# Projections from scaled f16 halves, and zero products ahead of the first attention product, in a one-core block of linear attention and a binary-weight FFN

### Which function is being tuned?

```python
# x: (2, 4096, 256), 16 heads of 16; FFN 512 -> 1024 -> 1024 -> 256 with boolean kernels
def attention(x):
    q, k = relu(x @ Wq.T + bq), relu(x @ Wk.T + bk)
    v = x @ Wv.T + bv
    idx = pi / 2 * arange(1, L + 1) / L                     # position in the sequence
    q_, k_ = [q * sin(idx), q * cos(idx)], [k * sin(idx), k * cos(idx)]   # by head
    kv = sum over the sequence of k_ (x) v
    z = 1 / maximum(q_ . (sum of k_), 1e-4)
    return ((q_ @ kv) * z) @ Wo.T + bo

def ffn(x):
    dense = lambda k, x: x @ where(k, 1.0, -1.0)
    h = relu(s0 * dense(k0, concat(x, -x))) * 2
    h = relu(s1 * dense(k1, h)) * 2
    return s2 * dense(k2, h)

x = x + layernorm(attention(layernorm(x)))
x = x + layernorm(ffn(layernorm(x)))
```

### Which lines change?

Per-row maxima of the weights are taken on DVE, sent through DRAM so that every partition has all of them, and turned into powers of two. With these the weights for k/v, q and o and the bias are scaled and split into f16 halves; the reverse factor is put into the instructions that read the sums. Chunks 0 to 3 still use f32r halves for k/v and q; chunks 4 to 15 use f16, and o does in all chunks. The work between the projections of the first stage is put in another order, and so are the loads of chunks 4, 5 and 6 against `load_rows(0)` and `load_rows(1)`. Eight products of zeros stand between the close of the first sums and the attention product of chunk 0.

```diff
-        wo_hi = sb("wo_hi", [P, KE, E], F32R)
-        wo_lo = sb("wo_lo", [P, KE, E], F32R)
+        wkvs_hi = sb("wkvs_hi", [P, KE, 2 * E], F16)
+        wkvs_lo = sb("wkvs_lo", [P, KE, 2 * E], F16)
+        wqs_hi = sb("wqs_hi", [P, KE, E], F16)
+        wqs_lo = sb("wqs_lo", [P, KE, E], F16)
+        wo_hi = sb("wo_hi", [P, KE, E], F16)
+        wo_lo = sb("wo_lo", [P, KE, E], F16)
...
-        xt_hi = sb("xt_hi", [P, KE, CH], F32R)
-        xt_lo = sb("xt_lo", [P, KE, CH], F32R)
+        xt_hi = sb("xt_hi", [P, KE, CH], F16)
+        xt_lo = sb("xt_lo", [P, KE, CH], F16)
...
-        att_hi = sb("att_hi", [P, KE, CH], F32R)
-        att_lo = sb("att_lo", [P, KE, CH], F32R)
+        att_hi = sb("att_hi", [P, KE, CH], F16)
+        att_lo = sb("att_lo", [P, KE, CH], F16)
...
-            return (att_hi, att_lo) if isinstance(a, int) and a == 1 else (xt_hi, xt_lo)
+            return first_x[a % 2] if full(a) else (xt_hi, xt_lo)
+
+        def full(a):
+
+            return isinstance(a, int) and a < FIRST_HALF
...
             load_x(3)
+            load_x(4)
             load_rows(0, 0)
             load_xr(0)
-            for a in range(4, 6):
-                load_x(a)
+            load_x(5)
+            load_x(6)
             load_rows(1, 1)
-            for a in range(6, NB + 2):
+            for a in range(7, NB + 2):
                 load_x(a)
...
             close_acc()
+            pe.wait_ge(s_kv, NB * T)
+            idle_products(8, ffp[0])
...
+            project(2)
+            act.wait_ge(s_ws, 10)
+            scaled_hi((wkvs_hi, wkv_f, w_up[:, 0:1]), (wqs_hi, wq_f, w_up[:, 2:3]))
+            project(3)
+            scaled_hi((wo_hi, wo_f, w_up[:, 3:4]), (bkv_hl, bkv_row[:], b_up[:]))
+            with act.Fori(FIRST_HALF, NB - 1) as a:
...
+                    nc.vector.scalar_tensor_tensor(out=dst, in0=src, scalar=w_down[:, 0:1], in1=row,
+                                                   op0=ALU.mult, op1=ALU.add).then_inc(s_kv, 1)
...
+            def weight_maxima():
+                nc.vector.tensor_reduce(w_top[:, 0:2], wkv_f.rearrange("p k (s f) -> p s k f", s=2), XY, ALU.max,
+                                        apply_absolute_value=True).then_inc(s_top, 1)
+                for n, w in ((2, wq_f), (3, wo_f)):
+                    nc.vector.tensor_reduce(w_top[:, n:n + 1], w, XY, ALU.max, apply_absolute_value=True
+                                            ).then_inc(s_top, 1)
...
+            def weight_scales():
+
+                dve.wait_ge(s_tops, 16)
+                nc.vector.tensor_reduce(w_max[:], tops.rearrange("p (n c) -> p c n", c=4), X, ALU.max).then_inc(s_ws, 1)
...
+            def scaled_lo(n, dst, src, by, hi):
+                dve.wait_ge(s_wsh, n)
+                nc.vector.scalar_tensor_tensor(out=dst, in0=src, scalar=by, in1=hi, op0=ALU.mult, op1=ALU.subtract
+                                               ).then_inc(s_wsl, 1)
+
+            def scaled_kv_q():
+                scaled_lo(1, wkvs_lo[:], wkv_f, w_up[:, 0:1], wkvs_hi[:])
+                scaled_lo(2, wqs_lo[:], wq_f, w_up[:, 2:3], wqs_hi[:])
...
-            split_w(2)
...
-            parts = {1: lambda: w0_half_part(0), 2: lambda: w0_half_part(1),
-                     3: lambda: (w0_difference(), q_odd(0)), 4: lambda: (w1_part(0), w1_part(1)),
-                     5: lambda: (w1_part(2), w1_part(3)), 6: lambda: (w2_whole(), q_odd(1))}
+            parts = {1: weight_maxima, 2: lambda: (weight_scales(), w0_half_part(0)),
+                     3: lambda: (scaled_kv_q(), w0_half_part(1)), 4: lambda: (w0_difference(), scaled_rest()),
+                     5: lambda: (q_odd(0), w1_part(0)), 6: lambda: (w1_part(1), w1_part(2))}
...
                 bias_kv(a, t, wide)
+                if t == 0:
+                    w1_part(3)
+                    w2_whole()
+                if t == 1:
+                    q_odd(1)
                 relu_k(a, t)
...
-            pool.wait_ge(s_wlo, 3)
+            pool.wait_ge(s_xn, 2 * T)
+            pool.wait_ge(s_top, 3)
+            pool.dma_start(tops_d, w_top[:]).then_inc(s_topd, 16)
+            pool.wait_ge(s_topd, 16)
+            pool.dma_start(tops, tops_d.rearrange("(o p) c -> o (p c)", o=1).to_broadcast([P, 4 * P])).then_inc(s_tops, 16)
+            pool.wait_ge(s_wsl, 3)
             q_even(0)
```

More of the change, by code:

```diff
@@ L35 @@
 F32 = mybir.dt.float32
+X, XY = mybir.AxisListType.X, mybir.AxisListType.XY
 F32R = mybir.dt.float32r
@@ L63 @@
 OUT_SCALE = 8.0 / H1_SCALE
-SHARE_BITS = int(np.float32(2.0 / P).view(np.uint32))
+SHARE = 64.0
+FIRST_HALF = 4
+EXPONENT = 0x7F800000
+TINY = 2.0 ** -100
+W_TOP = 2.0 ** 14
+ATT_DOWN = 2.0 ** -9
 def shape_tables():
@@ L85, in merged_rows, with build @@
     return (k * P + (c - turn) % (P // PW) * PW + r).reshape(-1)
-def build(nc, x, wq_t, wkv_t, wo_t, bq, bkv, bo, k0, k1, k2, scales, rows_d, cols_d, ident_d, mask_d, out):
+def build(nc, x, wq_t, wkv_t, wo_t, bq, bkv, bo, k0, k1, k2, scales, rows_d, cols_d, ident_d, mask_d, tops_d, out):
     ctx = ExitStack()
@@ L104, in build @@
         wkv_lo = sb("wkv_lo", [P, KE, 2 * E], F32R)
-        wo_hi = sb("wo_hi", [P, KE, E], F32R)
-        wo_lo = sb("wo_lo", [P, KE, E], F32R)
+        wkvs_hi = sb("wkvs_hi", [P, KE, 2 * E], F16)
[4 more added lines that the diff above has]
+        wo_lo = sb("wo_lo", [P, KE, E], F16)
+        w_top = sb("w_top", [P, 4])
+        b_top = sb("b_top", [P, 2])
+        w_max = sb("w_max", [P, 4])
+        w_exp = sb("w_exp", [P, 4])
+        w_neg = sb("w_neg", [P, 4])
+        w_up = sb("w_up", [P, 4])
+        w_down = sb("w_down", [P, 4])
+        b_up = sb("b_up", [P, 1])
+        o_down = sb("o_down", [P, 1])
+        half_up = sb("half_up", [P, 2])
+        pos_down = sb("pos_down", [P, 2, T, 2])
         bq_col = sb("bq_col", [P, KE])
@@ L131, in build @@
         zero_w = sb("zero_w", [P, CH], F16)
-        share = sb("share", [P, P], F32R)
-        bkv_hl = sb("bkv_hl", [P, 2 * E], F32R)
+        share = sb("share", [P, P], F16)
+        bkv_hl = sb("bkv_hl", [P, 2 * E], F16)
         hm = sb("hm", [P, 2, KE, PW])
@@ L139, in build @@
         qsc1 = sb("qsc1", [P, 2, KE, CH])
+        with ExitStack() as early:
+            first_x = tuple(tuple(early.enter_context(nc.sbuf_tensor("first_%d_%s" % (n, part), [P, KE, CH], F32R))
+                                  for part in ("hi", "lo")) for n in range(2))
         att = sb("att", [P, KE, CH])
         num_e = sb("num_e", [P, KE, CH])
+        ob = sb("ob", [P, T, E])
+        x2_hi = sb("x2_hi", [P, KE, CH], F16)
+        x2_lo = sb("x2_lo", [P, KE, CH], F16)
         den = sb("den", [P, CH])
         rec = num_e
-        att_hi = sb("att_hi", [P, KE, CH], F32R)
-        att_lo = sb("att_lo", [P, KE, CH], F32R)
+        att_hi = sb("att_hi", [P, KE, CH], F16)
+        att_lo = sb("att_lo", [P, KE, CH], F16)
         x1n = sb("x1n", [P, T, E])
-        ob = sb("ob", [P, T, E])
         low_half, high_half = mask[:, 4:5], mask[:, 5:6]
-        x2_hi = sb("x2_hi", [P, KE, CH], F16)
-        x2_lo = sb("x2_lo", [P, KE, CH], F16)
+        low_up, high_up = half_up[:, 0:1], half_up[:, 1:2]
         h1_hi = sb("h1_hi", [P, KF, CH], F16)
@@ L159, in build @@
         x_1 = fo
+        tops = fo[:].rearrange("p t e -> p (t e)")[:, 0:4 * P]
         wq_f = raw[:, 0, :].rearrange("p (k e) -> p k e", k=KE)
@@ L230, in build @@
         s_zero = sem("zero_ready")
-        s_bhi = sem("bkv_hi_ready")
         s_blo = sem("bkv_lo_ready")
@@ L236, in build @@
         s_ffw = sem("ffn_weights_ready")
+        s_top = sem("weight_maxima_by_row")
+        s_topd = sem("weight_maxima_in_dram")
+        s_tops = sem("weight_maxima_loaded")
+        s_ws = sem("weight_scales")
+        s_wsh = sem("scaled_weights_hi")
+        s_wsl = sem("scaled_weights_lo")
         s_xn = sem("xn_ready")
@@ L429, in project_q @@
                 hi, lo = halves(a)
+                w_hi, w_lo = (wq_hi, wq_lo) if full(a) else (wqs_hi, wqs_lo)
                 for h in range(KE):
                     m = slice(h * P, (h + 1) * P)
-                    passes(banks[h][:], [((wq_hi[:, k, m], wq_lo[:, k, m]), (hi[:, k, :], lo[:, k, :]))
+                    passes(banks[h][:], [((w_hi[:, k, m], w_lo[:, k, m]), (hi[:, k, :], lo[:, k, :]))
                                       for k in range(KE)]).then_inc(s_qp, 1)
@@ L440, in project_kv_biased @@
                 dst = banks[t % len(banks)][:]
-                passes(dst, [((xt_hi[:, k, m], xt_lo[:, k, m]), (wkv_hi[:, k, :], wkv_lo[:, k, :]))
+                passes(dst, [((xt_hi[:, k, m], xt_lo[:, k, m]), (wkvs_hi[:, k, :], wkvs_lo[:, k, :]))
                              for k in range(KE)], more=True)
@@ L449, in project_kv @@
                 hi, lo = halves(a)
-                passes(banks[t % len(banks)][:], [((hi[:, k, m], lo[:, k, m]), (wkv_hi[:, k, :], wkv_lo[:, k, :]))
+                w_hi, w_lo = (wkv_hi, wkv_lo) if full(a) else (wkvs_hi, wkvs_lo)
```

(97 more changed lines are left out.)

### What did one profiled run look like?

How to read it: one execution, slowest core, us unless ns; L and a number is a source line. 1 busy time by engine, 2 the same in 40 slices (tenths; PEclk the granted TensorE clock), 3 DMA queues, 4 the chain that set the end, 5 groups by cost and what they waited for, 6 DMA issues and landing times.

```text
span 947.6 us, 17768 instructions
## 1 busy us (share of the span) xinstructions
PE 931.2 (98%) x6382; PEld 555.4 (59%) x6382; DVE 652.5 (69%) x1524; ACT 440.5 (46%) x876; POOL 100.8 (11%) x126
## 2 busy tenths in 40 slices
PE   9999889999999999999999999999999999999997
PEld 6877655665656556565564646555555555555644
DVE  7687889657776767777578585857575857576243
ACT  5677555545544544444434343443434343434232
POOL 0110021102020110202002020201011111101000
PEclk9999999999999999999999999999999999999999
DMA  6442313240512305132130504141414141111010
GB/s 210 123 100 84 63 45 79 54 92 1 123 22 66 78 0 125 19 79 43 36 88 18 106 20 101 23 98 26 96 29 93 32 90 44 22 44 23 1 23 23
DMA packets 29158, 57.90 MB, mean 61 GB/s; under 512 B 7616, under 2 KB 10432, under 8 KB 29120
## 3 DMA queue, kind: packets, MB, share of 16 engines
q1 hardware_dynamic: 26960, 49.54, 21.3%
q0 software_dynamic: 2160, 7.87, 5.3%
HBM read 24.35 MB, written 16.25 MB: 43 GB/s over the span
## 4 chain that ended last, share of the span: by engine, by line
PE 89%; DVE 6%; ACT 2%; SPq 1%; DMA 1%; issue 1%; ACTq 0%; DVEq 0%
PE ffp L406 38%; PE wp L406 17%; PE acc L406 15%; PE yp L406 13%; PE acc L461 2%; PE wp L510 2%; PE yp L490 1%; PE wp L424 1%; SPq L330 1%; DMA xa<-x 1%; DVE den L1190 1%; ACT xn L783 1%; DVE h_lo L1038 1%; ACT q_all L798 0%; DVE att L1174 0%
## 5 line engine op out<-in xcount | busy, mean ns | idle before, releaser
L406 PE MATMUL ffp<-h_hi,w 128*128 128x512 f16 x704 | 267.3, 380 | 0.0
L406 PE MATMUL ffp<-h_lo,w 128*128 128x512 f16 x704 | 266.8, 379 | 0.0
L1038 DVE SCALAR_TENSOR_TENSOR h_lo<-ffp,h_hi 128x512 f16<-128x512 f32 x152 | 104.0, 688 | 146.8 <-ACT h_hi L840 146.6
L840 ACT ACTIVATE h_hi<-ffp 128x512 f16<-128x512 f32 x152 | 90.1, 592 | 161.8 <-PE ffp L406 161.6
L406 PE MATMUL acc<-h_hi,w 128*128 128x512 f16 x320 | 121.4, 379 | 0.0
L406 PE MATMUL acc<-h_lo,w 128*128 128x512 f16 x320 | 121.3, 379 | 0.0
L406 PEld LDWEIGHTS ffp<-h_hi,w 128*128 128x128 f16 x704 | 68.8, 98 | 89.0 <-issue 11.3
L406 PEld LDWEIGHTS ffp<-h_lo,w 128*128 128x128 f16 x704 | 69.0, 98 | 77.2
L406 PE MATMUL yp<-w,h_hi 128*128 128x256 f16 x496 | 110.4, 273 | 0.0
L406 PE MATMUL yp<-w,h_lo 128*128 128x256 f16 x496 | 110.2, 273 | 0.0
L1543 POOL DMA_DIRECT2D out<-fo x15 | 13.4, 892 | 548.0 <-ACT fo L846 548.0
(11 more groups left out here) (249 smaller groups left out, 1672.5 us busy)
## 6 DMA issues: line engine op xcount, KB each, us to landing
q_dup<-q_all SPq DMA_DIRECT2D x256, 64.0 KB
x1n<-x SPq DMA_DIRECT2D x16, 512.0 KB, 3.4
out<-x1n SPq DMA_DIRECT2D x15, 512.0 KB, 2.8
out<-fo POOLq DMA_DIRECT2D x15, 512.0 KB, 5.4
xa<-x SPq DMA_DIRECT2D x14, 512.0 KB, 3.4
pos_rows<-pos_rows_in SPq DMA_DIRECT2D x16, 256.0 KB, 3.0
h_hi<-k SPq DMA_DIRECT2D x2, 512.0 KB, 8.5
xa<-x SPq DMA_DIRECT2D x2, 256.0 KB, 2.9
```

The costliest lines, as they stand in the source:

```text
L406: return nc.tensor.matmul(dst, lhs, rhs, start=start, stop=stop)
L840: nc.scalar.activation(dst, hidden_bank(n, second)[:], ACT.Relu).then_inc(s_hh, 1)
L1038: return nc.vector.scalar_tensor_tensor(out=dst, in0=src, scalar=scalar, in1=hi, op0=sign_op, op1=ALU.subtract)
```

### What were the times without the change?

| | before |
|---|---|
| time, median of 3 runs | 949.01 us (948.48 to 949.39) |
| profiled execution | 949.32 us, span 947.6 us, granted clock 0.996 |
| PE busy | 931.2 us (98%) |
| DVE, ACT, POOL busy | 69%, 46%, 11% |
| chain that ended last | PE 89%, DVE 6%, ACT 2% |
| load of a chunk into `xa` | 512 KB, median 3.4 us from issue to landing |
| idle time of PE before the attention product of chunk 0 | 2.03 us, ended by the head matrices (DVE `hm`), to 99.26 us |
| granted clock, 98 to 100, 100 to 102, 102 to 104 us | 0.93, 0.50, 0.72 |
| the transposes of chunk 8 start | 95.07 us |
| the products that close the first sums | start at 96.82 us, take 0.41 us |

### What was expected?

TensorE, busy 98% of the span, was taken to set the time once the FFN runs. Terms: 949.0 - 7.7 - 0.8 + 8.0 = 948.5 us; predicted 948.0 us, between 944.0 and 952.0 us.

### What happened to the run time?

| | before | after |
|---|---|---|
| time, median (lowest to highest) | 949.15 us (948.35 to 949.87) | 952.39 us (949.56 to 953.22) |
| profiled execution, span | 947.6 us | 951.3 us |
| granted clock of TensorE in it | 0.996 | 0.987 |
| PE busy | 931.2 us | 924.0 us |
| DVE busy | 652.5 us | 662.3 us |

What follows compares the result with a forecast made beforehand.

Steps and rivals of the forecast that it cites:

- f16 products: k/v, q and o projections on PE: shorter products than f32r, mostly from chunk 8 on, counted as 7.7 us saved.
- the zero products: Eight, in PE's 2.0 us wait for the head matrices: keep up the clock, granted at 0.50 just behind; worth about 0.8 us.
- the new order of the first stage: First stage: reordered work and loads, with weight conversions in the last chunk, counted as 8.0 us added to the sum.
- The late chunk 7: First stage: its load lands at 83 us, its transposes move from 82.8 to about 89.6 us; stage closes about 7.5 us later.
- The half clock behind an idle PE: First stage, after PE idles for the late chunk: a half clock costing about 0.5 us.
- The rival that was named: First stage: DVE and PE absorb half of the late chunk in their slack, ending at 944.5 us; no chance of its own.

### Why the prediction of 948.0 us was wrong

The prediction summed three terms: f16 products save 7.7 us, the zero products save 0.8 us, the new order of the first stage costs 8.0 us; 948.5 us in all, given as 948.0 us in a range of 944.0 to 952.0 us. Measured were 952.39 us, slower by 0.31% (0.25 to 0.37%). The main cause of the longer time is the order of the first stage, which makes the load of chunk 7 late: it costs 9.2 us in the profiled execution, and the prediction named it but priced it too low. The step that failed is the price of the zero products: they were to gain 0.8 us and brought a half clock to a place where it counts.

- **The f16 products: right.** From the transposes of chunk 0's output to the end the profiled execution takes 809.33 us against 817.45 us, 8.1 us less against 7.7 us forecast. Twelve products went from 2.76 us to 2.59 us. Every kernel with f16 halves had 808.5 to 809.3 us there, every one with f32r 816.6 to 817.6 us.

- **The late chunk 7: the mechanism right, its size short by 1.2 us.** The forecast was that the query product of chunk 0, moved on DVE from the projection of chunk 3 to that of chunk 5, holds back the next position rows, whose 16 copies take 10.4 us of issue ahead of the load of chunk 7. So it came: the product ran at 68.07 us, the copies from 69.81 us for 10.36 us, the load was issued at 80.2 us, and DVE sat idle for 10.91 us until 84.09 us (83 us was forecast). The load of chunk 7 stood behind these copies before, too; what is new is that they start at 69.81 us and not at 50.88 us. The transposes of chunk 7 started at 90.99 us, not at 89.6 us: 8.2 us later than before instead of 6.8 us. PE had been idle for 10.11 us, and the transposes and sums behind it ran at a granted clock of 0.50 (92 to 94 us), in 1.97 + 1.67 us against 0.87 + 1.13 us before, 1.6 us more where the step allowed 0.5 us. The three groups of 12 f16 products behind them gave back 0.7 us, which the step did not count, and the rest was 0.1 us longer instead of 0.7 us. So the first sums were closed 9.2 us later, not 8.0 us. The load of chunk 7 put ahead of the copies, and nothing else, gave 941.07 us, 11.3 us less; the new order alone, in the kernel with f32r halves, gave 957.24 us, 8.2 us more than before. The maxima, scales and conversions of the weights are not needed for the delay and do not cause it by their length: with all of them in place the sums were closed at 97.93 us once chunk 7 came in time. Their order does touch it, though. The position rows and the copies behind them also wait for the other query product of chunk 0, on POOL, which now waits for the last scaled weight part (`wo_lo`) and ran at 59.93 us for 3.08 us, where it ran at 38.89 us for 2.52 us before. So putting the DVE product back alone would free them near 63.0 us and not at 50.5 us as before, an estimate from these lines that no run tested.

- **The zero products: the step that failed, 0.8 us forecast as a gain, 1.7 us measured as a loss.** The forecast took the clock of 0.50 behind the head matrices for a cost on the path. It was not: from the first copy out of the sums to the first product of the group ahead of the o projection of chunk 0 it took 113.15 - 97.33 = 15.82 us before, with that half clock, 122.38 - 106.53 = 15.85 us after, without it, and 15.83 us in the kernel after without the eight zero products, with it again. DVE leads there: from its first copy out of the sums to the denominators it took 101.76 - 97.33 = 4.43 us before and 110.93 - 106.53 = 4.40 us after, with the clock at 1.00. PE, at the full clock and with shorter f16 products, only ran out of work sooner. It idled 3.06 us instead of 0.81 us ahead of the o projection of chunk 0, the granted clock fell to 0.50 from 122 to 128 us, and the five zero products and 24 o products took 6.72 us instead of 4.04 us, with DVE waiting for them. The stretch from the closed sums to the transposes of chunk 0's output grew by 2.6 us. Without the eight zero products the 29 products took 3.80 us, the stretch was 32.51 us instead of 35.44 us, and the kernel took 950.70 us; with 14 more that bridge the idle time these were 3.80 us, 32.53 us and 950.58 us. The zero products do it together with the f16 halves: the idle time ahead of the o projection was 0.81 us before, 1.74 us with f16 halves alone, 2.25 us with the zero products put into the kernel before, and 3.06 us with both. Put into the kernel before, they left the median where it was (949.05 us).

- **The half clock behind an idle PE.** In the kernel after the granted clock was 0.50 behind 3.06 us of idle time, as at 90.99 us behind 10.11 us; with the idle time bridged by 14 zero products the 29 products took 3.80 us instead of 6.72 us. The Trainium skill, "TensorE: Matmul & The Clock Gate", section "HAM oscillation — how this bites in real kernels", tells of bursts of matmuls with waits between them, each of which starts throttled, and of keeping PE busy as the remedy. The trace agrees with both. It also shows the fall behind an idle time as short as 2.03 us, ahead of the attention product of chunk 0 in the kernel before, so here it does not take a long one.

- **The rival that was named, slack that absorbs half of the late chunk and 944.5 us, did not come.** The norm of chunk 7 began 84.09 - 74.36 = 9.7 us later, its transposes 8.2 us later, so 1.5 us was absorbed; behind them there was no slack, and the shift was 9.2 us at the close of the sums. With the chances at 0.38 for faster and 0.39 for the same, too little was left for slower.

The sum with the measured terms is 947.6 + 9.2 + 2.6 - 8.1 = 951.3 us, the span of the profiled execution. With the load of chunk 7 put ahead and the gap bridged, the same f16 kernel took 939.49 us, 1.08% (0.89 to 1.26%) less than before.

### What carries over to other kernels?

Where a single buffer is reloaded from an in-order queue, moving its last reader moves every load that stands behind the reload: follow the queue to the first load that someone waits for, and add the issue time of what stands between. Before paying an engine's clock or speed with filler work, look which engine leads in that stretch; if another does, a faster engine only arrives early, idles longer ahead of the next product that counts, and can be slow exactly there. A change with a real gain on the bottleneck can end slower by such a step, so split the span at two or three fixed instructions and compare the parts.

### What was not expected of the hardware?

- The idle time of PE alone did not decide whether the clock fell. Ahead of the o projection of chunk 0, 2.25 us of idle time ended at the half clock in the kernel before with zero products (five zero products in 2.31 us) and at the full clock in the kernel before with the new order of the first stage (the same five in 1.25 us).
- The time came in groups from one execution of the same kernel to the next: 948.24 to 948.44 us at a granted clock of 0.999 and 949.66 to 952.02 us below it, for the kernel before with the zero products. One execution was traced, at 951.36 us and with the half clock; that the fast ones lack it is not shown. The Trainium skill, "TensorE: Matmul & The Clock Gate", section "What's actually happening", says that the chip's watch on PE's activity does not start anew with the kernel, so that the moment of a clock change differs between runs; these groups and the two outcomes of 2.25 us fit that, and no run here tests it.
- Sixteen copies of 64 KB cost SP 10.36 us to issue, 0.65 us each, three times the 3.4 us that a load of 512 KB takes from issue to landing. The Trainium skill, "DMA: Bandwidth & Descriptors", section "Issuing engines are not separate DMA queues", calls the time on the sequencer "usually small relative to the DMA itself". For one load the trace agrees: that of chunk 7 took 0.58 us to issue and landed 3.85 us after its issue began. Sixteen issues in a row add up to more than a load, and started 19 us later than before they made chunk 7 late.
